# Mixture-of-experts kernel: late blocks in the order of the batch in which they begin, results fetched and combined per batch beside the last blocks

## The edit

The 23 late blocks are no longer ordered by expert alone. Each expert's blocks are put in three classes by its row count after batches 5, 6 and 7 (counted from 0): blocks that the first six batches begin, those that batch 6 begins, those that batch 7 begins. The table is built over 24 "virtual experts" (class, expert). Row counts are therefore taken at batches 5, 6 and 7 in place of 5 and 7; the wide operations of the table act on 128x552 elements where they acted on 128x184, and there are five of them instead of four; the set-up of step sizes and of the blocks already taken is moved to the word `took`, between blocks 0 and 1. CLOSED is (31, 35): when 31 blocks are done, all results of batches 0 to 5 are in `expert_out`, at 35 those of batch 6. SyncE fetches batch 0 after its load of block 36, batch 1 after that of 37, batches 2 to 5 after that of 38, batch 6 at 35 blocks and batch 7 after all 39. VectorE combines batches 0 to 4 after its steps 34 to 38, and 5 to 7 afterwards. The scratch array `Le` lies in `KT` in place of `Xh`.

```diff
@@ -44,6 +44,10 @@
 assert EB % TURN == 0 and EB * BT <= TOP * T * EARLY - E * (BT - 1) + BT - 1
 TURNS = (LATE - 2) // TURN
 HELD = 5
+CLASSES = 3
+VE = CLASSES * E
+SNAPS = sorted({EARLY - 1, B - 3, B - 2, B - 1})
+CLOSED = [(TOP * T * (B - 2 + k) + E * (BT - 1)) // BT for k in range(CLASSES - 1)]
 RW = D + 2
 KW = NS * (P + SUB)
 LW = P + E
@@ -162,8 +166,12 @@
         SlotI = [sa(f"SlotI{u}", [P, TOP, C], U32) for u in range(2)]
         Nb = sa("Nb", [P, 4, E])
         NbI = sa("NbI", [P, 2, E], I32)
-        Le = Xh[:].rearrange("p c d -> p (c d)")[:, 0:2 * LATE * E].rearrange("p (a j e) -> p a j e", a=2, e=E)
+        Le = KT[:].rearrange("p c k -> p (c k)")[:, 0:2 * LATE * VE].rearrange("p (a j v) -> p a j v", a=2, v=VE)
         Bl = sa("Bl", [P, 4, LATE])
+        Cn = sa("Cn", [P, CLASSES, E])
+        CnI = sa("CnI", [P, 2, VE], I32)
+        Ve = sa("Ve", [P, 4, VE])
+        Step = sa("Step", [P, 2, VE])
         NbE = sa("NbE", [P, 6, E])
         LeE = Xh[:].rearrange("p c d -> p (c d)")[:, 0:2 * EB * E].rearrange("p (a j e) -> p a j e", a=2, e=E)
         BlE = sa("BlE", [P, 4, EB])
@@ -284,12 +292,13 @@
             return step, early
-        def run_blocks(eng, step):
+        def run_blocks(eng, step, then=lambda j: None):
             with eng.Fori(0, TURNS) as i:
                 for r in range(TURN):
                     step(i * TURN + (EB + r), r, i + EB // TURN, 2)
             for j in range(EB + TURNS * TURN, NBLK):
                 step(j, j % TURN, j // TURN, NBLK - 1 - j)
+                then(j)
         def nothing(j, r, turn):
             pass
@@ -344,23 +353,48 @@
             for u in range(2):
                 sp.wait_ge(s[f"scat{u}"], 16 * TOP * C * B // 2)
             sp.wait_ge(s["tab_row"], 2)
-            with sp.Fori(0, LATE // RING) as i:
+            loops = (CLOSED[0] + 5 - EB) // RING
+            with sp.Fori(0, loops) as i:
                 for r in range(RING):
                     next_load(i * RING + (EB + r), r)
-            for j in range(EB + LATE // RING * RING, NBLK):
-                next_load(j, j % RING)
-            for r in range(TURN):
-                sp.wait_ge(s[f"ysc{r}"], 16 * BH * (1 + len(range(EB + r, NBLK, TURN))))
-            sp.wait_ge(s[f"ysc{TURN}"], 16 * BH * (EB - TURN))
+            def results(blocks):
+                for r in range(TURN):
+                    sp.wait_ge(s[f"ysc{r}"], 16 * BH * (1 + sum(j % TURN == r for j in range(EB, blocks))))
+                sp.wait_ge(s[f"ysc{TURN}"], 16 * BH * (EB - TURN))
             yv = y_dram.rearrange("(b p n) d -> p b (n d)", p=P, b=B)
-            for b in range(B):
+            def fetch(b):
                 sp.dma_start(Y[:, b, :, :, :].rearrange("p k c d -> p (k c d)"), yv[:, b, :]).then_inc(s[f"y_in{b}"], 16)
             ov = out.rearrange("b (c p) d -> p b c d", p=P)
-            for b in range(B):
+            def store(b):
                 sp.wait_ge(s["yfin"], b + 1)
                 sp.dma_start(ov[:, b, :, :], X[:, b, :, :]).then_inc(s["out_dma"], 16)
+            rest = range(EB + loops * RING, NBLK)
+            next_load(rest[0], rest[0] % RING)
+            results(CLOSED[0])
+            for b, j in enumerate(rest[1:]):
+                fetch(b)
+                next_load(j, j % RING)
+            for b in range(len(rest) - 1, B - 2):
+                fetch(b)
+            store(0)
+            store(1)
+            results(CLOSED[1])
+            fetch(B - 2)
+            for b in range(2, B - 3):
+                store(b)
+            results(NBLK)
+            fetch(B - 1)
+            for b in range(B - 3, B):
+                store(b)
             sp.wait_ge(s["out_dma"], 16 * B)
@@ -918,10 +952,16 @@
                                 axis=AX.X, op=ALU.add).then_inc(s["place2"], 1)
                 wait(dve, "place2", b + 1)
                 v.tensor_copy(SlotI[u][:], Slot[:]).then_inc(s["slotu"], 1)
-                if b == EARLY - 1:
-                    wait(dve, "cnt_e", 1)
-                    v.tensor_tensor(NbE[:, 0, :], bPos[:, CNT:CNT + E], RegE[:], ALU.subtract).then_inc(s["cnt_sb"], 1)
-                    wait(dve, "cnt_sb", 1)
+                if b in SNAPS:
+                    wait(dve, "cnt_ps", SNAPS.index(b) + 1)
+                    n = bPos[:, CNT:CNT + E]
+                    if b == EARLY - 1:
+                        v.tensor_tensor(NbE[:, 0, :], n, RegE[:], ALU.subtract).then_inc(s["cnt_sb" if b < B - 3 else "table0"], 1)
+                    if b >= B - 3:
+                        v.tensor_tensor(Cn[:, b - (B - 3), :], n, RegE[:], ALU.subtract).then_inc(s["cnt_sb"], 1)
+                    if b == B - 1:
+                        v.tensor_copy(PadAt[:], n).then_inc(s["pad_at"], 1)
+                    wait(dve, "cnt_sb", SNAPS.index(b) + 1)
             chain = [0]
@@ -952,43 +992,59 @@
                 v.scalar_tensor_tensor(Tab[:, 0, 0:EB], BlE[:, 2, :], float(BT), BlE[:, 3, :], ALU.mult, ALU.add).then_inc(s["tab_row"], 1)
                 dve.wait_ge(s["tab_e"], 1)
-            def late_counts():
-                took, before, ahead = NbE[:, 3, :], NbE[:, 4, :], NbE[:, 5, :]
+            def steps():
+                reg, each = Step[:, 0, :], Step[:, 1, :]
+                v.tensor_copy(reg.rearrange("p (k e) -> p k e", k=CLASSES),
+                              RegE[:].rearrange("p (o e) -> p o e", o=1).to_broadcast([P, CLASSES, E])).then_inc(s["steps"], 1)
+                v.memset(each, 1.0).then_inc(s["steps"], 1)
+                dve.wait_ge(s["steps"], 2)
+                for k in range(CLASSES):
+                    v.memset(each[:, k * E + E - 1:k * E + E], float(1 - E) if k < CLASSES - 1 else 0.0).then_inc(s["steps"], 1)
+                v.memset(Ve[:, 3, VE - 1:VE], float(1 << 20)).then_inc(s["steps"], 1)
+                dve.wait_ge(s["steps"], 3 + CLASSES)
+            def took_blocks():
+                took, before = NbE[:, 3, :], NbE[:, 4, :]
+                steps()
                 link(v.tensor_scalar(took, NbE[:, 2, :], float(EB), None, ALU.min))
                 link(v.tensor_tensor(before, NbE[:, 2, :], NbE[:, 1, :], ALU.subtract))
                 link(v.tensor_scalar(before, before, float(EB), None, ALU.min))
                 link(v.tensor_tensor(took, took, before, ALU.subtract))
-                dve.wait_ge(s["cnt_ps"], 1)
-                link(v.tensor_tensor(Nb[:, 0, :], bPos[:, CNT:CNT + E], RegE[:], ALU.subtract))
-                v.tensor_tensor(PadAt[:], Nb[:, 0, :], RegE[:], ALU.add).then_inc(s["pad_at"], 1)
-                link(v.tensor_scalar(NbI[:, 0, :], Nb[:, 0, :], float(BT - 1), None, ALU.add))
-                link(v.tensor_scalar(NbI[:, 1, :], NbI[:, 0, :], BT.bit_length() - 1, None, ALU.logical_shift_right))
-                link(v.tensor_copy(Nb[:, 1, :], NbI[:, 1, :]))
-                link(v.tensor_copy(ahead, Nb[:, 1, :]))
-                link(v.tensor_tensor(ahead[:, 0:E - 1], Nb[:, 1, 0:E - 1], took[:, 1:E], ALU.subtract))
-                link(v.tensor_tensor(Nb[:, 2, :], Nb[:, 1, :], took, ALU.subtract))
-                link(v.tensor_tensor_scan(Nb[:, 3, :], Ones[:, 0:E], Nb[:, 2, :], 0.0, ALU.mult, ALU.add))
+            def late_counts():
+                dve.wait_ge(s["sc_ps"], C * B)
+                above, many, ends = Ve[:, 0, :], Ve[:, 1, :], Ve[:, 2, :]
+                link(v.tensor_scalar(CnI[:, 0, :], Cn[:].rearrange("p k e -> p (k e)"), float(BT - 1), None, ALU.add))
+                link(v.tensor_scalar(CnI[:, 1, :], CnI[:, 0, :], BT.bit_length() - 1, None, ALU.logical_shift_right))
+                link(v.tensor_copy(above, CnI[:, 1, :]))
+                link(v.tensor_tensor(many[:, 0:E], above[:, 0:E], NbE[:, 3, :], ALU.subtract))
+                link(v.tensor_tensor(many[:, E:], above[:, E:], above[:, 0:VE - E], ALU.subtract))
+                link(v.tensor_tensor_scan(ends, Ones[:, 0:VE], many, 0.0, ALU.mult, ALU.add))
+                link(v.tensor_tensor(many, above, ends, ALU.subtract))
+                link(v.scalar_tensor_tensor(above, many, float(BT), Step[:, 0, :], ALU.mult, ALU.add))
+                link(v.tensor_tensor(Ve[:, 3, 0:VE - 1], above[:, 1:], above[:, 0:VE - 1], ALU.subtract))
             def over_late(a):
-                return a.rearrange("p (o e) -> p o e", o=1).to_broadcast([P, LATE, E])
+                return a.rearrange("p (o v) -> p o v", o=1).to_broadcast([P, LATE, VE])
             def late_experts():
-                jn = Jn[:, 0:LATE].rearrange("p (j o) -> p j o", o=1).to_broadcast([P, LATE, E])
-                link(v.tensor_tensor(Le[:, 0, :, :], over_late(Nb[:, 3, :]), jn, ALU.is_le))
-                link(v.tensor_reduce(Bl[:, 0, :], Le[:, 0, :, :], axis=AX.X, op=ALU.add))
-                v.tensor_scalar(Tab[:, 1, EB:], Bl[:, 0, :], float(E - 1), None, ALU.min).then_inc(s["tab_e"], 1)
-                link(v.tensor_tensor(Le[:, 1, :, :], Le[:, 0, :, :], over_late(NbE[:, 5, :]), ALU.mult))
```

(39 more changed lines are left out.)

## The computation

```python
# B, T, D = 8, 512, 128; E = 8 experts, top K = 2, hidden size 512
h = layernorm(x) * (1 + ca) + sa
x = x + ga * gated_linear_attention(h)          # per batch, over T tokens
h = layernorm(x) * (1 + cb) + sb
probs = softmax(h @ router_w.T)                 # 8 experts
vals, idx = top_k(probs, 2)
for eid in range(8):
    w = sum(where(idx == eid, vals, 0))
    out = out + w[:, None] * (gelu(h @ w1[eid].T) @ w2[eid].T)
return x + gb * out
```

## The kernel as it stood

| | before |
|---|---|
| median of 3 runs | 397.15 us (394.92 to 397.5) |
| the profiled execution | 398.77 us, span 396.9 us |
| PE busy | 332.8 us, 84% |
| VectorE (DVE) busy | 252.2 us, 64% |
| ScalarE (ACT) busy | 246.6 us, 62% |
| GpSimd (POOL) busy | 170.3 us, 43% |
| 370 to 397 us: PE / DVE busy | 0.00 us / 15.97 us |
| 280 to 345 us: PE / DVE busy | 65.00 us / 26.12 us |
| fetches of `expert_out` | 8 of 512 KB, 7.3 us median from issue to landing |
| stores of `out` | 8 of 256 KB, 3.7 us |

### Profiler output for the unedited kernel

How to read it: one execution, slowest core, us unless ns; L and a number is a source line. 1 busy time by engine, 2 the same in 40 slices (tenths; PEclk the granted TensorE clock), 3 DMA queues, 4 the chain that set the end, 5 groups by cost and what they waited for, 6 DMA issues and landing times.

```text
span 396.9 us, 8434 instructions
## 1 busy us (share of the span) xinstructions
PE 332.8 (84%) x2300; PEld 286.6 (72%) x2301; DVE 252.2 (64%) x812; ACT 246.6 (62%) x563; POOL 170.3 (43%) x212
## 2 busy tenths in 40 slices
PE   3899899898998989899874978799999999999100
PEld 2547588594867859487664978799999999999000
DVE  4356889999999899878876452654333344431097
ACT  4639497887979878795823654755566655655000
POOL 5000000532607144170621754478888767776400
PEclk9999899999999999999988898899999999999755
DMA  6960000010101001010120321135432222210196
GB/s 178 298 267 3 0 2 1 20 36 8 49 2 35 22 20 36 0 56 1 35 61 13 83 69 41 49 90 147 123 102 75 69 67 72 76 40 28 59 378 197
DMA packets 27414, 28.85 MB, mean 73 GB/s; under 512 B 4285, under 2 KB 22112, under 8 KB 27248
## 3 DMA queue, kind: packets, MB, share of 16 engines
q1 hardware_dynamic: 22832, 19.92, 16.6%
q0 software_dynamic: 4544, 8.47, 6.5%
HBM read 16.62 MB, written 12.67 MB: 74 GB/s over the span
## 4 chain that ended last, share of the span: by engine, by line
PE 61%; DVE 22%; issue 8%; ACT 4%; DMA 2%; DVEq 1%; POOL 1%; SPq 0%; POOLq 0%; ACTq 0%
PE ps L1279 17%; PE ps L1146 5%; PE ps L1265 5%; PE ps L1267 4%; PE ps L1266 4%; PE ps L1205 4%; PE ps L1119 4%; PE ps L1181 2%; PE ps L1196 2%; DVE PT L824 2%; DVE Ms L856 2%; DVE O L861 2%; PE ps L1069 2%; PE ps L1248 2%; PE ps L1155 2%
## 5 line engine op out<-in xcount | busy, mean ns | idle before, releaser
L420 POOL DMA_INDIRECT expert_rows<-HR,SlotI x64 | 72.2, 1128 | 21.2 <-issue 21.2
L1279 PE MATMUL ps<-W,G 128*128 x624 | 78.8, 281 | 0.0
L1279 PEld LDWEIGHTS ps<-W,G 128*128 128x128 f32 x624 | 76.0, 198 | 0.0
L431 POOL DMA_INDIRECT expert_out<-YS,Ids x62 | 65.5, 1057 | 21.8 <-issue 20.2
L408 POOL TENSOR_TENSOR PadP<-IdRw 128x1 f32<-128x1 f32 x47 | 10.8, 230 | 144.6 <-DVE HR L908 128.4
L1265 PE MATMUL ps<-XThi,W1b 128*128 128x256 f32 x156 | 48.1, 308 | 8.6 <-ACT G L623 4.9
L1000 DVE CAST W1b<-W 128x1024 fp32r x39 | 27.4, 702 | 38.0 <-PE ps L1267 33.6
L623 ACT ACTIVATE G<-ps 128x512 f32<-128x512 f32 x78 | 46.4, 598 | 6.5 <-PE ps L1267 0.9
L1267 PE MATMUL ps<-XThi,W1b 128*128 128x256 f32 x156 | 44.7, 287 | 0.0
L1266 PE MATMUL ps<-XTlo,W1b 128*128 128x256 f32 x156 | 44.6, 286 | 0.0
L640 ACT ACTIVATE YS<-ps,Ids 128x128 f32<-128x128 f32 x62 | 19.4, 365 | 37.6 <-PE ps L1279 37.6
(11 more groups left out here) (192 smaller groups left out, 648.1 us busy)
## 6 DMA issues: line engine op xcount, KB each, us to landing
XR<-expert_rows SPq DMA_DIRECT2D x39, 130.0 KB
Y<-expert_out SPq DMA_DIRECT2D x8, 512.0 KB, 7.3
W<-in_w1T SPq DMA_DIRECT2D x1, 2048.0 KB, 8.4
W<-in_w2T SPq DMA_DIRECT2D x1, 2048.0 KB, 12.8
out<-X SPq DMA_DIRECT2D x8, 256.0 KB, 3.7
expert_rows<-PadRow SPq DMA_DIRECT2D x9, 130.0 KB
expert_rows<-HR,SlotI POOLq DMA_INDIRECT x64, 2.4
expert_out<-YS,Ids POOLq DMA_INDIRECT x62, 2.4
```

The lines of the kernel that those rows point to most:

```text
L420: nc.gpsimd.indirect_dma_start(rows_dram, bass.IndirectOffsetOnAxis(ap=SlotI[u][:, k, c:c + 1], axis=0), HR[u][:, k, c, :], None, bounds_c ...
L431: nc.gpsimd.indirect_dma_start(y_dram, bass.IndirectOffsetOnAxis(ap=Ids[to][:, half, 0:1], axis=0), YS[to][:, half, :], None, bounds_check ...
L1279: ins = mm(bank_y(j, r)[:, half * D:(half + 1) * D], G[r % 2][:, k, t], w2, start=(k == 0), stop=(k == KH - 1))
```

## On the chip

The edit saved 3.3% of the run time.

| | before | after |
|---|---|---|
| median | 396.2 us (394.92 to 397.5, 4 runs) | 382.85 us (381.18 to 385.92, 4 runs) |
| ratio | | 0.9672, 95% interval 0.9595 to 0.9749 |
| profiled execution | 398.77 us, span 396.9 us | 381.84 us, span 379.1 us |
| PE / DVE / GpSimd busy | 332.8 / 252.2 / 170.3 us | 327.6 / 253.7 / 172.8 us |
| mean granted clock of PE | 0.943 | 0.971 |

The account below looks back on a forecast made before the run. The prediction took PE to pace the blocks at 3.44 us, with a serial tail of fetch, combines and store behind them. Sum: 397.15 - 14.5 (seven combines) + 0.4 (table and extra count) = 383.0 us, range 380.5 to 387.0.

Parts of the forecast that it names:

- The main term, 14.5 us: Serial tail at the end: seven combines of 2.07 us leave it; one fetch, one combine and one store stay.
- The seven are hidden: VectorE beside the late blocks: a step with a combine takes 4.1 us against PE's 3.44; slack shrinks but does not end.
- 0.4 us for the table: Table building: about 2 us more wide operations less 0.8 us, against 2.03 us of VectorE slack; 0.4 us counted with extra count.
- the size forecast: The table's wide operations on VectorE: triple in size, from 0.34 us to perhaps 0.7 to 0.8 us.
- The strongest way to a loss: Late blocks: six fetches sharing queue and DMA engines each hold blocks 2.5 us; 15 us back, 398 us; held unlikely.

Follow-up runs that it names:

- the later one: The changed kernel run once more without edit, on the variants' chip, against the kernel before: 385.85 us (5 runs), ratio 0.9736, 10.2 us below.

## Review

### Why the prediction was right

**Main cause, shown.** Seven of the eight combines left the serial tail behind the last matrix product. They took 2.07 us each, and the tail fell from 28.79 to 15.88 us, by 12.91 us. With all fetches early but the combines held until the last fetch had landed, the kernel took 397.44 us against 396.08 before (ratio 1.004); with the combines allowed, in either of two places, it took 382.7 to 386.0 us on the same chip. Early fetches are a condition, not a gain: one fetch latency remains in the tail either way.

**The main term, 14.5 us.** The prediction took seven combines of 2.07 us out of the tail and left one fetch, one combine and one store as they were. That is right in mechanism and 1.6 us too large in size, because the sum left out two terms. The first: GpSimd became slower while VectorE combined. The first scatter of a block went from 0.99 to 1.32-1.39 us and the 128x1 multiplication before it from 0.19 to 0.52 us. GpSimd fell behind PE, and the last fetch was issued 7.01 us after the last product, not 5.97. The second: from the issue of the last fetch to the combine behind it were 3.95 us, not 3.54. Two stores were issued right behind that fetch. In three profiles with these two stores the distance was 3.95, 3.98 and 3.83 us, in the one with all stores held back 3.41; no run moved the stores alone, so this cause stays open.

**What slows GpSimd.** It is VectorE's combines, not the transfers: with the fetches in flight and the combines held back, the scatters stayed at 0.99 us and the distance at 5.97 us. The Trainium skill, "SBUF — State Buffer", section "Who interferes with whom", says that a VectorE operation with two inputs in SBUF contends with GpSimd instructions that read SBUF, through a shared read port. All three operations of a combine have two such inputs, and this case's trace agrees for the 128x1 multiplication, whose inputs are in SBUF (0.19 against 0.52 us). That the port is the cause was argued, not tried.

**"The seven are hidden."** Right, with more room than the prediction gave. It had a step of VectorE with a combine at 4.1 us against PE's 3.44, so that the slack before PE's products would shrink from 2.03 to 1.4 and 0.8 us. The step took 3.44 us (low parts at 348.87, 352.31 and 355.75), because VectorE had idled three times in a block, 1.03, 0.59 and 0.45 us in the one before, together 2.07 us, as long as a combine. The slack was 2.03 us before block 37 and 1.81 before block 38, and combine 0 did not wait for its fetch.

**"0.4 us for the table."** Too small to be told apart from nothing. At a mean granted clock of 0.942 to 0.943 the kernel before took 398.1 to 398.5 us (four executions, mean 398.33; two more at this clock took 398.82 and 399.39), the new order and table alone 398.3 to 399.1 (five, mean 398.57): 0.24 us, or nothing with the two more. The traces show no cost: in two profiles with the same clock of 0.943, the kernel before and the changed one with its combines held back, PE starts its w1 products at 231.37 and 231.14 us ahead of the table and at 263.51 and 263.26 behind it, and ends the last w2 product at 368.11 and 367.86. The wide operations had the size forecast, 0.72 to 0.73 us each. But the slack that was to hide them was nearly used up: the lead of VectorE over PE at block 10 fell from 2.03 us to 0.05 in one profile and 0.5 in four others. By that lead a slightly larger table would have delayed PE; none was tried.

**The strongest way to a loss**, fetches holding loads and scatters back, did not occur: PE kept its pace of 3.43 us to the last block in every profile.

**Why the total still came out at 383.0.** Two things hid the miss of 1.6 us. The forecast counted down from 397.15 us, the median of three executions of the kernel before; the four of the result have 396.2. Measured, the gain was 13.35 us against 14.1 forecast in the first comparison and 10.2 us in the later one, with medians of 382.85 us (four executions) and 385.85 us (five) for the same program. The spread between these is the clock's: at the lowest clock of each kernel, 0.942 to 0.943 before and 0.958 after, the times are 398.33 and 385.83 us, 12.5 us apart. These levels belong together by an estimate: in the tail PE is idle and the granted clock is 0.57 over 28.8 us before and 0.59 to 0.62 over 15.8 us after, which leaves a mean clock of 0.972 before and 0.973 after for all that lies ahead of the tail. So the change is worth about 12.5 us, near the 12.9 us of the tails. Both medians lie within the range of 380.5 to 387.0 us, and the agreement with 383.0 to 0.15 us is luck of the clock.

### What to carry to other kernels

When results are combined behind the last block, count what each piece adds to the serial tail and what remains when all but one are moved: moving the transfers alone bought nothing here, moving the vector work bought 12.9 us of 14.4. Give each moved operation a price on its neighbours too: the combines beside the blocks cost 1.04 us of GpSimd time in the tail, although PE and not GpSimd paced the blocks. And compare profiles from a common event near the change: the spans said 17.8 us, the tails 12.9. Where the time scatters with the clock, compare executions in which the clock ahead of the changed part was alike.

### What the runs showed of the hardware that was not expected

**The scatter of the times is the clock of PE ahead of the late blocks.** The kernel before took 392.89 us at a mean granted clock of 0.955, 394.4 to 395.7 us at 0.949 to 0.951, 396.1 to 397.5 us at 0.946 to 0.947, and 398.1 to 399.4 us at 0.942 to 0.943; the changed kernel 381.2 and 381.8 us at 0.971, 382.7 at 0.965, 383.9 at 0.962, and 385.5 to 386.0 at 0.958. The 4.9 us between the two first profiles ahead of the last product arise at three places, each behind a pause of PE. From 44 to 48 us the granted clock was 0.57 before and 1.00 after, and the kernel before fell 1.7 us behind; at PE's products from 239 us on, behind a pause of 2.57 us, it lost 1.6 us more, and from 253 us on, behind one of 2.00 us, another 1.6 us. From there to the last product the distance stayed at 4.9 us.

Two kernels whose code is the same up to the last blocks, the changed one and the one with all combines after the last block step, show the same. Timelines of PE, w2 products of the same blocks (L1346), first of the changed kernel in its second profile, then of the other:

```profile
237.87 1.95 PE L1346 MATMUL ps<-W,G 128*128 x16
243.95 1.95 PE L1346 MATMUL ps<-W,G 128*128 x16
251.45 2.08 PE L1346 MATMUL ps<-W,G 128*128 x16
```

```profile
236.62 3.51 PE L1346 MATMUL ps<-W,G 128*128 x16
244.25 1.95 PE L1346 MATMUL ps<-W,G 128*128 x16
250.91 3.21 PE L1346 MATMUL ps<-W,G 128*128 x16
```

The same 16 products take 1.95 us at a granted clock of 1.00 (2.4 GHz) and 3.51 us at 0.53 (nearly all of it at 1.2 GHz), and the same program meets either level. PE pauses for some 2 us in this stretch (2.02 us before 248.28 us in the first profile after the change, 2.00 us before 251.62 us in the kernel before); from 250 to 262 us the clock was granted at 1.00 in the first and at 0.86 in the second. What decides between them was not tried. The Trainium skill, "TensorE: Matmul & The Clock Gate", section "What's actually happening", says of a kernel's first products that the same kernel can show different numbers of cold ones (at the lower clock) from run to run. The two profiles of the changed kernel show such a difference in the middle of the program: behind the same pause of 2.02 us the second had a granted clock of 0.50 from 248.76 to 251.45 us, and it ended the last product 1.8 us later.
